# How an inverse square root of 128x32 values is taken in a retention stage, and where the last two row tiles of the second feed-forward stage get their LayerNorm statistics

## The diff under test

There are two parts.

1. The inverse square root of the 128x32 values, once per sequence. Before: VectorE takes a reciprocal, ScalarE a square root of it, and GpSimd improves that root by four small multiplications and additions. After: GpSimd raises the value to the power -0.5 in one instruction, ahead of the first gather or scatter of the sequence instead of behind it, and VectorE and ScalarE take no part.
2. The LayerNorm statistics of row tile 15, and the shift (-mean times the inverse deviation) of the tiles 14 and 15. Before: `vector_resume` makes the statistics of tile 15 and the shift of 14 before the first job, and `vector_jobs` makes the shift of 15 behind the first `split_x`. After: `vector_between` makes the statistics of 15 and the shift of 14 behind both `split_h` of job 0, and the shift of 15 behind both `split_h` of job 1.

```diff
     def vector_between(dve, layer, i, routing):
-        t = BESIDE[layer] + i
-        if layer == 0 and t < TILES:
+        t = BESIDE[layer] + i + layer
+        if t < TILES:
             row_stats(dve, layer, t)
-        t = BESIDE[layer] + i - 1
-        if layer == 0 and BESIDE[layer] <= t < TILES:
-            shift_rows(dve, layer, t)
+        t = BESIDE[layer] + i - (1 - layer)
+        if BESIDE[layer] <= t < TILES:
+            dve.wait_ge(rstd_done, nth_beside(layer, t) + 1)
+            if t >= BESIDE[layer] + 2:
+                dve.wait_ge(xn_done, SUB * (t - 1))
+            dve.scalar_tensor_tensor(shifted[t % 2][:], mv[t % 2][:, :, 0], -1.0, rstd[t % 2][:], ALU.mult, ALU.mult)\
+               .then_inc(shift_done, 1)
...
     def vector_resume(dve):
...
-        dve.wait_ge(m["ret_updated"], SEQS)
-        row_stats(dve, 1, BESIDE[1] + 1)
-        shift_rows(dve, 1, BESIDE[1])
...
         split_x(mine[0])
-        if layer == 1:
-            shift_rows(dve, 1, BESIDE[1] + 1)
...
     # retention, ScalarE
-        def take_root(b):
-            act.wait_ge(norm_step, NORM * (b + 1))
-            act.activation(root[:], inverse[:], ACT.Sqrt, scale=-0.5).then_inc(root_done, 1)
...
     # retention, VectorE, norm_power
-            dve.scalar_tensor_tensor(ssum[:], ssum[:], -0.5 / VD, denom[:], ALU.mult, ALU.add).then_inc(norm_step, 1)
-            dve.wait_ge(norm_step, base + 4)
-            dve.reciprocal(inverse[:], ssum[:]).then_inc(norm_step, 1)
+            dve.scalar_tensor_tensor(ssum[:], ssum[:], 1.0 / VD, denom[:], ALU.mult, ALU.add).then_inc(norm_step, 1)
...
     # retention, GpSimd
-        def refine_root(b):
-
-            pool.wait_ge(root_done, b + 1)
-            pool.tensor_tensor(inverse[:], ssum[:], root[:], ALU.mult).then_inc(refine_step, 1)
-            pool.wait_ge(refine_step, REFINE * b + 1)
-            pool.tensor_tensor(inverse[:], inverse[:], root[:], ALU.mult).then_inc(refine_step, 1)
-            pool.wait_ge(refine_step, REFINE * b + 2)
-            pool.tensor_tensor(inverse[:], inverse[:], one_half[:], ALU.add).then_inc(refine_step, 1)
-            pool.wait_ge(refine_step, REFINE * b + 3)
-            pool.tensor_tensor(ssum[:], inverse[:], root[:], ALU.mult).then_inc(refine_step, 1)
+        def root(b):
+
+            pool.wait_ge(norm_step, NORM * (b + 1))
+            pool.tensor_tensor(ssum[:], ssum[:], power[:], ALU.pow).then_inc(root_done, 1)
 
         def sequence(b, par):
+            if after(b, 1):
+                root(b - 2)
             meanwhile(b, 0)
-            if after(b, 1):
-                refine_root(b - 2)
```

More of the change, by code:

```diff
@@ L1103, in retention_programs @@
     half_neg = sb("half_neg", [P, TB])
-    root, inverse, one_half = sb("root", [P, TB * HEADS]), sb("inverse", [P, TB * HEADS]), sb("one_half", [P, TB * HEADS])
+    power = sb("power", [P, TB * HEADS])
     v = [sb(f"v{i}", [P, TB, PAIRS, 3, VD]) for i in range(2)]
@@ L1145, in retention_programs @@
     norm_step, root_done, r_gated, norm_applied = sem("norm_step"), sem("root_done"), sem("r_gated"), sem("norm_applied")
-    refine_step = sem("refine_step")
     gated_turned, gated_t_done, out_done, x_updated = sem("gated_turned"), sem("gated_t_done"), sem("out_done"), m["ret_updated"]
     jobs_over = 16 * JOBS
-    STATS, NORM, REFINE = 2 * TB, 5, 4
+    STATS, NORM = 2 * TB, 4
     def first(b):
@@ L1450, in sequence @@
                 take_off(b, p)
-                if p == 0:
-                    if after(b, 1):
-                        take_root(b - 2)
-                    if not first(b):
-                        magnitudes(b - 1, 3)
+                if p == 0 and not first(b):
+                    magnitudes(b - 1, 3)
                 if p == 1:
@@ L1482, in scalar @@
             sequence(b, b % 2)
-        take_root(seqs - 2)
         magnitudes(seqs - 1, 3)
@@ L1488, in scalar @@
         take_r(seqs - 1, 1)
-        take_root(seqs - 1)
         take_gated(seqs - 2)
@@ L1494, in vector_prepare @@
         dve.memset(half_neg[:], -0.5)
-        dve.memset(one_half[:], 1.5)
+        dve.memset(power[:], -0.5)
         dve.memset(eps[:], LN_EPS).then_inc(preset, 1)
@@ L1581, in norm_denominator @@
             dve.wait_ge(norm_step, base + 1)
-            dve.scalar_tensor_tensor(denom[:], denom[:], -0.5 * RMS_EPS, denom[:], ALU.mult, ALU.mult).then_inc(norm_step, 1)
+            dve.scalar_tensor_tensor(denom[:], denom[:], RMS_EPS, denom[:], ALU.mult, ALU.mult).then_inc(norm_step, 1)
         def norm_power(b):
@@ L1598, in norm_apply @@
             dve.wait_ge(r_gated, b + 1)
-            dve.wait_ge(refine_step, REFINE * (b + 1))
+            dve.wait_ge(root_done, b + 1)
             dve.tensor_tensor(wide, wide, ssum[:].unsqueeze(2).to_broadcast([P, TB * HEADS, VD]), ALU.mult)\
@@ L1719, in gpsimd @@
             sequence(b, b % 2)
-        refine_root(seqs - 2)
+        root(seqs - 2)
         apply_gates(seqs - 1, 1)
-        refine_root(seqs - 1)
+        root(seqs - 1)
     return {"sync_load": sync_load, "sync": sync, "tensor": tensor, "scalar_prepare": scalar_prepare, "scalar": scalar,
```

## The computation

```python
x = x + 0.5 * _L0_ffn_ref(_layernorm(x), ...)
x = x + _L0_attn_ref(_layernorm(x), ...)
x = x + 0.5 * _L0_ffn_ref(_layernorm(x), ...)

# in _L0_attn_ref, 16 heads, 8 key and 16 value columns each, T = 256
scores = jnp.einsum('bhtd,bhsd->bhts', q, k) * mask
denom = jnp.clip(jnp.abs(scores).sum(-1, keepdims=True), 1.0, 50000.0)
ret = jnp.einsum('bhts,bhsv->bthv', scores / denom, v)
ret = ret * jax.lax.rsqrt(jnp.mean(ret * ret, axis=-1, keepdims=True) + EPS)
gated = (x @ W_g + b_g) * ret.reshape(Bx, Tx, H * VD)
return gated @ W_o + b_o

# in _L0_ffn_ref: a shared expert and the best 2 of 8 routed experts for each row
shared = new_gelu(xf @ Wfc_s + bfc_s) @ Wproj_s + bproj_s
topk_p, topk_i = jax.lax.top_k(jax.nn.softmax(xf @ Wr, axis=-1), 2)
```

## Baseline

| | |
|---|---|
| median of 3 runs | 1475.0 us (1474.37 to 1479.5) |
| the profiled execution's own time | 1474.37 us |
| its span in the trace | 1472.5 us |
| mean granted TensorE clock | 0.953 |
| busy: TensorE matmul / weight load | 1304.3 (89%) / 1029.1 (70%) |
| busy: VectorE / ScalarE / GpSimd | 1114.5 (76%) / 1014.6 (69%) / 785.7 (53%) |
| chain that ended last | TensorE 42%, VectorE 9%, issue 6%, ScalarE 5% |

### One profiled run, no edit

The page is one execution under the profiler, slowest core; times in us unless marked ns, Lnnn a source line. Parts: engine busy times, 40 slices in busy tenths (PEclk is TensorE's granted clock), DMA queues, the critical chain, the costliest instruction groups (busy, mean ns, idle before and its releaser), DMA issues.

```text
span 1472.5 us, 31392 instructions
## 1 busy us (share of the span) xinstructions
PE 1304.3 (89%) x10776; PEld 1029.1 (70%) x10776; DVE 1114.5 (76%) x2385; ACT 1014.6 (69%) x1894; POOL 785.7 (53%) x868
## 2 busy tenths in 40 slices
PE   5698899989999499999999899997999999999950
PEld 5487677868887367777777666775777888888840
DVE  5787867655888489999988888884776666788862
ACT  1376568877887277777777667874867888888620
POOL 2288606882575355655623225554726882466476
PEclk9999999999999599999999999998999999999985
DMA  9614346756775354554544324441135775676122
GB/s 287 187 39 154 132 125 190 238 177 178 210 210 161 132 165 157 163 162 133 166 141 138 123 90 154 158 138 32 60 99 161 219 211 177 200 232 199 49 75 77
DMA packets 204990, 224.54 MB, mean 152 GB/s; under 512 B 17824, under 2 KB 159520, under 8 KB 204832
## 3 DMA queue, kind: packets, MB, share of 16 engines
q1 hardware_dynamic: 146208, 167.98, 37.3%
q0 software_dynamic: 16384, 33.59, 7.5%
q10 hardware_dynamic: 42240, 20.98, 4.8%
HBM read 132.29 MB, written 90.19 MB: 151 GB/s over the span
## 4 chain that ended last, share of the span: by engine, by line
PE 42%; DVE 9%; issue 6%; ACT 5%; POOL 1%; DMA 1%; ACTq 0%; DVEq 0%; POOLq 0%; SPq 0%
PE psum L1241 5%; PE psum L1276 5%; PE psum L1261 5%; PE psum L474 3%; PE psum L493 3%; PE psum L476 3%; PE psum L475 3%; PE psum L495 3%; PE psum L494 3%; DVE ret_masked L1568 3%; PE psum L1316 2%; ACT ffn_h L617 2%; PE psum L1212 1%; POOL ring L1068 1%; PE psum L458 1%
## 5 line engine op out<-in xcount | busy, mean ns | idle before, releaser
L1068 POOL DMA_INDIRECT ring<-y_slots,slot x256 | 280.9, 1097 | 196.8 <-DMA y_slots<-ffn_y_rows 79.6
L975 DVE TENSOR_TENSOR ffn_h_lo<-ffn_h,ffn_h_hi 128x1024 fp32r<-128x1024 f32 x224 | 274.5, 1225 | 7.8
L617 ACT ACTIVATE ffn_h<-psum,ffn_w_up 128x512 f32<-128x512 f32 (+1 forms) x384 | 215.0, 615 | 21.6 <-PE psum L476 16.1
L1042 POOL DMA_INDIRECT x_slots<-ffn_xn_late,slot x128 | 159.4, 1245 | 130.5 <-DVE slot L877 92.1
L965 DVE TENSOR_TENSOR ffn_x_lo<-psum,ffn_x_hi 128x512 fp32r<-128x512 f32 x112 | 77.3, 690 | 169.1 <-ACT ffn_x_hi L592 168.6
L1415 ACT ACTIVATE ret_absed<-ret_masked 128x1536 f32<-128x1536 f32 x128 | 189.7, 1482 | 1.8 <-PE psum L1276 0.8
L1409 ACT ACTIVATE ret_masked<-psum 128x256 f32<-128x256 f32 x256 | 98.3, 384 | 118.6 <-DVE ret_masked L1568 117.8
L1568 DVE TENSOR_TENSOR ret_masked<-psum,ret_mask 128x512 f32<-128x512 f32 x256 | 172.6, 674 | 9.3 <-PE psum L1241 9.3
L1042 POOL DMA_INDIRECT x_slots<-xn_early,slot x128 | 143.8, 1124 | 61.9 <-issue 33.8
L973 DVE CAST ffn_h_hi<-ffn_h 128x1024 fp32r<-128x1024 f32 x224 | 155.9, 696 | 6.2 <-PE psum L495 6.2
L474 PE MATMUL psum<-ffn_x_hi,ffn_w_up 128*128 128x512 f32 (+1 forms) x384 | 141.2, 368 | 14.8 <-DVE ffn_x_lo L965 14.8
(11 more groups left out here) (204 smaller groups left out, 3102.4 us busy)
## 6 DMA issues: line engine op xcount, KB each, us to landing
ffn_w_up<-up_rows SPq DMA_DIRECT2D x96, 514.0 KB, 4.3
qk_copies<-ret_parts SPq DMA_DIRECT2D x128, 256.0 KB
ret_qk<-qk_copies SPq DMA_DIRECT2D x32, 1024.0 KB, 5.3
ffn_xj<-x_slots SPq DMA_DIRECT2D x80, 256.0 KB, 4.3
y_slots<-ffn_y_rows ACTq DMA_DIRECT2D x80, 256.0 KB
x_slots<-ffn_y_rows SPq DMA_DIRECT2D x40, 256.0 KB, 4.3
up_rows<-ffn_w_down SPq DMA_DIRECT2D x8, 512.0 KB, 4.1
ring<-y_slots,slot POOLq DMA_INDIRECT x256, 3.3
```

What stands on the lines that cost most here:

```text
L617: last = act.activation(to[:, cols], up_ps[c % UP_RING][:, cols], ACT.Gelu_apprx_tanh, bias=added[:, c:c + 1])
L975: dve.tensor_tensor(h_lo[s][:], buf[:], h_hi[s][:].bitcast(F32), ALU.subtract).then_inc(lo_done, 1)
L1042: pool.indirect_dma_start(m["x_slot_rows"][half], slots_of(half, k), xn_rows(half * HALF + k // 2), None)\
L1068: pool.indirect_dma_start(ring[:, k % G_RING, :], None, m["y_slot_rows"][half], slots_of(half, k % BLOCKS))\
```

## Timing with the edit

Run time went up by 0.69%.

| | before | after |
|---|---|---|
| median | 1478.58 us (8 runs) | 1488.07 us (8 runs) |
| lowest to highest | 1474.10 to 1481.03 us | 1485.35 to 1490.62 us |
| ratio after / before | | 1.0069 (95% interval 1.0053 to 1.0087; the two medians alone give 1.0064) |
| the profiled execution's own time / span | 1474.37 / 1472.5 us | 1484.72 / 1482.9 us |
| GpSimd busy | 785.7 us | 929.4 us |

A forecast was written before the change was run, and what follows sets the result against it. TensorE was taken to bound retention, busy 15.71 of 16 us, with VectorE close behind at 14.96. The terms -3 - 1.3 + 1 + 9.3 + 1.5 gave about +7.5 us, so 1482 us, range 1473 to 1489.

The forecast's parts named there:

- The forecast of this part: Second feed-forward layer: late shifts make the Gelu of job 1 6 us late and that of job 2 about 9.3 us.
- TensorE's clock: Start of the second feed-forward layer: TensorE's gap of some 5 us may lower the clock for a moment, 1.5 us.
- GpSimd's late scatter: Second feed-forward layer: the scatter ends 13 us later, just in time for the first routed job, itself 9 us later.
- the gain of the power: Retention and its two ends: -3 us in 32 sequences, -1.3 us for a table load, +1 us behind the last sequence.
- The table load: Ahead of job 0, second feed-forward layer: without the square root the Gelu's 1.28 us load should vanish, -1.3 us.
- The 3 us in retention: Retention: 0.1 of TensorE's 0.3 us idle time per sequence is gained, 3 us in 32 sequences.
- The exposed end: Behind the last sequence of retention: only there is the 5.46 us power exposed, for about 1 us.
- The rival of the forecast: Retention: VectorE and ScalarE, not TensorE, set the pace; each sequence gains 0.4 us, kernel ends at 1467 us.

## Review

### Why the time rose by 0.7%: ScalarE waited for a shift that VectorE made too late

**The forecast as a whole.** It was 1482 us in a range of 1473 to 1489, worked out as 7.5 us on top of the 1475.0 us of three runs; the 1488.07 us lie near its upper end. In eight runs the kernel before has its median at 1478.58 us, so 3.6 of the 6.1 us between forecast and measurement come from the starting point. The change itself cost 9.5 us between medians (7.8 to 12.9 by the ratio's interval), 2 us more than forecast: the loss was sized well, and the gain that was set against it was too large.

**The main cause.** In the second feed-forward layer ScalarE normalises row tile 14 between the Gelus of job 0 and job 1, and tile 15 between those of jobs 1 and 2. For each it needs a tiny instruction of VectorE, the shift (0.13 us, 128x4 values). The change moved these two from around the start of job 0 to behind both halves of `split_h`, the one for tile 14 of job 0 and the one for tile 15 of job 1. ScalarE then stood still for 5.72 and 5.04 us, TensorE behind it for 4.85 us at the first of them and 3.0 us at the second, and from job 1 to job 8 of that layer the kernel took 56.9 instead of 47.2 us. With this part of the change alone the kernel took 1490.61 us, 1.0077 (1.0061 to 1.0092) times the 1478.58 us of before; with the other part alone, 1478.47 us, 0.9995 (0.9984 to 1.0005) times it. With the shift of tile 15 alone late it took 1482.63 us.

**The forecast of this part was right.** I had read from the order of the instructions that the Gelu of job 1 would start 6 us late and that of job 2 about 9.3 us late, because the second wait is for work that the first had delayed, and had added 1.5 us for TensorE's clock: 10.8 us. Counted from `split_x` of job 0, they started 5.1 and 9.6 us late in the full change, and 5.8 and 10.8 us late in the kernel with this part alone, which was 11.4 us slower than before (9.0 to 13.6). It was also right that nothing takes the delay back: in the kernel before TensorE was busy 18.00 of 18 us from 1046 to 1064 us.

**The clock.** In the kernel after, TensorE idled 4.85 us and its next matmuls, on 512 columns each, were slower. Its own rows (timeline; the first two are from before the gap):

```profile
1039.35 0.40 PE L474 MATMUL psum<-ffn_x_hi,up_shared 128*128 128x512 f32 x1
1039.58 0.40 PE L475 MATMUL psum<-ffn_x_lo,up_shared 128*128 128x512 f32 x1
...
1045.65 0.63 PE L475 MATMUL psum<-ffn_x_lo,up_shared 128*128 128x512 f32 x1
1046.08 0.63 PE L476 MATMUL psum<-ffn_x_hi,up_shared 128*128 128x512 f32 x1
```

Those behind the gap take 0.63 us and follow one another at 0.43 us, the 1.2 GHz level; those ahead of the gap took 0.40 us and followed at 0.23 us, the 2.4 GHz level. The Trainium skill, "TensorE: Matmul & The Clock Gate", section "Wait — 56ns, not 53.3ns?", has 426.7 and 215.7 ns from start to start for 512 columns at the two levels; these rows agree within 0.02 us. How much this costs differs from one execution to the next: the jobs 3 to 8 took 35.7 us in the profiled execution of the kernel after, as before, but 37.2 to 37.6 us in those of three kernels that also had a late shift, with mean granted clocks of 0.69 to 0.87 from 1046 to 1064 us against 0.94. So 1.5 to 1.8 us is what the lower clock went with in jobs 3 to 8 there, the size that I had forecast, though these traces do not give its cost by itself. For the kernel with only the shift of tile 15 late I had expected 0 to 2 us and measured 3.5. The lower clock, which I had left out, can account for that, and so can the 2.5 us that I had taken off for the power; which of the two it was is not shown.

**GpSimd's late scatter is harmless, as forecast.** GpSimd writes the rows for the routed jobs behind its own wait for the statistics of tile 15. It did so 12 us later, counted from job 0 (13 were forecast), and was still in time. With the statistics of tile 15 made early, so that GpSimd had no such wait at all, the kernel took 1488.42 us, as much as the full change with its 1488.07 us.

**The step that failed: the gain of the power.** In place of a reciprocal on VectorE, a root on ScalarE and four small operations on GpSimd, one power on GpSimd makes the inverse square root. I had put this at -3 us in retention and -1.3 us for a table load ahead of the first Gelu, and +1 us behind the last sequence: -3.3 us together. Alone it measured -0.1 us between medians, and by the ratio's interval between -2.4 and +0.7 us. Term by term, in the traces:

- The table load was mis-sized. Before, the Gelu's 1.28 us load stood at 1031.11, ahead of job 0, and I took it off whole. But there ScalarE has time: TensorE, at half clock after the idle end of retention, feeds it one product every 1.2 to 1.3 us. Without the load, ScalarE starts the first Gelu 1.3 us sooner and then waits between Gelus. From job 0 to job 1 the kernel after took 6.34 instead of 6.71 us, which would be 0.4 us, but the four executions without the load took 6.3 to 7.5 us and the two with it 6.7 and 7.1 us, so no gain of the load can be told from their spread. The longest, 7.47 us, is that of the kernel with the power alone, where TensorE's granted clock was 0.50 until 4.8 us behind the `split_x` of job 0; in the kernel before it was already 0.94 in the stretch that begins 3.4 us behind it. The rows of that execution show one product for each Gelu, with a wait between them:

```profile
1033.71 0.69 ACT L617 ACTIVATE ffn_h<-psum,biases 128x512 f32<-128x512 f32 x1 [2.52 <-PE psum L476]
1034.93 0.69 ACT L617 ACTIVATE ffn_h<-psum,biases 128x512 f32<-128x512 f32 x1 [0.53 <-PE psum L476]
1036.27 0.69 ACT L617 ACTIVATE ffn_h<-psum,biases 128x512 f32<-128x512 f32 x1 [0.65 <-PE psum L476]
1037.49 0.69 ACT L617 ACTIVATE ffn_h<-psum,biases 128x512 f32<-128x512 f32 x1 [0.53 <-PE psum L476]
```

- The 3 us in retention are near the measured size (2.1 to 3.2 us in the four traces with the power), but by luck, as my reason was another. I had taken 0.1 us off every sequence for VectorE and ScalarE. In the steady part, sequence 1 to 10, every kernel takes 139.0 us: TensorE sets the pace there (busy 128.8 of 132 us from 550 to 682 us in the kernel before), and work taken off the others buys nothing. Of the gain, 1.2 us matches a second table load that I had overlooked, that of the square root itself, at the first sequence that uses it (next fence; 14.40 us from sequence 0 to 1 in both kernels with the root, 13.2 us in all four with the power). The rest, 0.9 to 2.0 us, came between sequences 10 and 30, most of it from 17 to 28, where VectorE also has the routing of the next layer to do and TensorE was busy only 166.3 of 178 us (800 to 978 us). What exactly was gained there is not shown.

```profile
534.20 0.38 ACT L1409 ACTIVATE ret_masked<-psum 128x256 f32<-128x256 f32 x1 [1.48 <-DVE ret_masked L1568]
534.60 1.28 ACT L1434 ACT_TABLE_LOAD   x1
535.90 0.23 ACT L1434 ACTIVATE ret_root<-ret_inverse 128x32 f32<-128x32 f32 x1
```

  The Trainium skill, "ScalarE: Activation LUTs", section "What ACT_TABLE_LOAD costs", states 1283 ns for the load and 2.66 us in all with the drain. The trace agrees on the 1.28 us; of the 2.66 us this path shows 1.2 us, and at the Gelu no gain that can be told from the spread. A table load costs what the engine's consumer waits for it.
- The exposed end cost 1.5 instead of 1 us. Behind the last sequence `norm_apply`, which scales by the result, waited 1.36 us for the power and came 1.1 us later behind VectorE's reduction than before. The other 0.4 us is in the last section; it follows from a wait of 0.68 us for the power before the last, which I had also taken for hidden.

```profile
1023.84 0.69 DVE L1580 TENSOR_TENSOR ret_r_sb<-ret_r_sb,ret_ssum 128x512 f32<-128x512 f32 x1 [1.36 <-POOL ret_ssum L1669]
```

**The rival of the forecast.** It was that VectorE and ScalarE pace retention, so that each sequence gains 0.4 us and the kernel ends at 1467 us. That number does not follow from its own terms: 32 times 0.4 us in place of the 3 us make it 1472.7 us. The nine sequences of 139.0 us in every kernel speak against it.

**What stays open.** Leaving out the load at the first Gelu, the terms of the power add up to between -0.6 and -1.7 us (-1.2, -0.9 to -2.0, +1.5), and timed alone it lies between -2.4 and +0.7 us. Put on top of the late shifts it seems to gain more: 1490.61 us without it and 1488.07 us with it, though the intervals of their ratios to the kernel before overlap. Whether the power gains some 2 us or nothing, and whether it gains more where the shifts are late, is not settled; alone it costs at most 0.7 us.

### What to carry to other kernels

When an instruction moves within an engine's program order, list who waits for its result and ask where that waiter stands in its own order: two instructions of 0.13 us, each put behind 3.8 us of other work, held up two engines and cost 10 us, since their consumer stood ahead of a Gelu that TensorE needed. Where two such waits feed each other, walk through the order job by job and add them up; 9.3 us of delay were forecast so, and the traces show 9.6 and 10.8 us. Work taken off engines that do not set the pace gave nothing in the steady part (139.0 us for nine sequences in every kernel), and a table load is worth only what its engine's consumer really waits for it.

### What the runs showed of the hardware that was not expected

**Small GpSimd operations block VectorE, the long power does not.** Behind the last sequences of the kernel after, a VectorE instruction that takes 0.19 us everywhere else took 1.27 us. It had started 0.05 us after a GpSimd multiplication, and ended 0.05 us after it:

```profile
1015.16 0.69 DVE L1580 TENSOR_TENSOR ret_r_sb<-ret_r_sb,ret_ssum 128x512 f32<-128x512 f32 x1 [0.68 <-POOL ret_ssum L1669]
...
1015.96 1.27 POOL L1664 TENSOR_TENSOR ret_r_sb<-ret_r_sb,ret_gates 128x512 f32<-128x512 f32 x1 [0.91 <-ACT ret_r_sb L1418]
1016.01 1.27 DVE L1564 SCALAR_TENSOR_TENSOR ret_denom<-ret_denom 128x32 f32<-128x32 f32 x1
```

It happened in all four kernels with the power, since the wait for it, 0.68 us in the first row, moved that instruction onto the multiplication. The 0.4 us above go with it: from VectorE's reduction of sequence 30 to that of the last sequence it took 9.1 instead of 8.7 us. The same collision was frequent in the kernel before, where GpSimd's `add_bias` fell on a short VectorE instruction, mostly one of 0.34 us, 24 times in the 32 sequences:

```profile
566.65 1.03 DVE L901 TENSOR_SCALAR xn_early<-x,mv_late,rstd_late 128x128 f32<-128x128 f32 x2
...
566.87 0.73 POOL L1678 TENSOR_TENSOR x<-x,ret_bo 128x256 f32<-128x256 f32 x1
```

Of VectorE's instructions, 26 took over 0.4 us more than the median of their line in the trace before and 5 in the trace after, each of them beside such an addition or multiplication; the power moved `add_bias` to a later time, where it met two. The Trainium skill, "SBUF — State Buffer", section "SBUF: two separate sides", says of the port pair that VectorE and GpSimd share that "the other fully blocks"; the rows with the addition and the multiplication agree in the main, as VectorE's instructions there ended 0.05 and 0.08 us behind GpSimd's. The power does not follow that: two pairs of the same kind of instruction ran inside one power of the kernel after at full speed, 0.60 and 0.59 us for two each. In that trace 297 VectorE instructions lay wholly inside one of the 32 powers, and none took over 0.04 us more than the median of its kind.

```profile
797.00 5.43 POOL L1669 TENSOR_TENSOR ret_ssum<-ret_ssum,ret_power 128x32 f32<-128x32 f32 x1 [1.08 <-DVE ret_ssum L1574]
...
798.44 0.60 DVE L1507 TENSOR_SCALAR ret_xn<-x,ret_mv,ret_rstd 128x128 f32<-128x128 f32 x2
...
799.55 0.59 DVE L898 TENSOR_SCALAR xn_early<-x,mv_late,rstd_late 128x128 f32<-128x128 f32 x2
```

So 174 us of GpSimd powers in the shadow of a busy VectorE cost it nothing that can be seen here.
